# Joint denominators with one reciprocal, and comparisons by a sign function, in a fused attention and expert-filter kernel

**Profile.** How to read it: one execution, slowest core, us unless ns; L and a number is a source line. 1 busy time by engine, 2 the same in 40 slices (tenths; PEclk the granted TensorE clock), 3 DMA queues, 4 the chain that set the end, 5 groups by cost and what they waited for, 6 DMA issues and landing times.

```text
span 340.6 us, 9901 instructions
## 1 busy us (share of the span) xinstructions
PE 303.6 (89%) x3189; PEld 167.7 (49%) x3189; DVE 317.0 (93%) x1394; ACT 264.9 (78%) x448; POOL 274.0 (80%) x527
## 2 busy tenths in 40 slices
PE   7999999979898989898889888898989898988786
PEld 3554564353445444545455444454444545445345
DVE  6799989899999999999999999999999999999681
ACT  3799987986787877787878777878778787877781
POOL 7389886817779898989898988889999989898930
PEclk9999999987999999999999999999999999999999
DMA  4766666236112121213040403030302130000001
GB/s 123 214 168 179 180 173 168 78 90 99 52 45 63 36 83 31 82 32 101 12 110 5 112 3 112 3 111 18 97 27 84 28 88 18 3 19 2 19 17 31
DMA packets 45887, 24.82 MB, mean 73 GB/s; under 512 B 5452, under 2 KB 45708, under 8 KB 45836
## 3 DMA queue, kind: packets, MB, share of 16 engines
q1 hardware_dynamic: 45836, 24.20, 26.3%
HBM read 15.54 MB, written 8.39 MB: 70 GB/s over the span
## 4 chain that ended last, share of the span: by engine, by line
PE 52%; ACT 20%; DVE 12%; issue 11%; POOL 5%; ACTq 0%; POOLq 0%; DVEq 0%
PE bank L716 11%; PE bank L745 7%; PE SJ L696 6%; PE bank L738 5%; ACT Eb L466 4%; PE SI L655 4%; ACT s_sb L389 3%; DVE top L1079 3%; DVE negm L1053 3%; PE bank L773 2%; PE bank L774 2%; ACT onT L449 2%; DVE r_sb L1102 2%; ACT Osb L436 2%; PE SI L569 2%
## 5 line engine op out<-in xcount | busy, mean ns | idle before, releaser
L1053 DVE TENSOR_REDUCE negm<-SI 128x4 f32<-128x1024 f32 x128 | 153.1, 1208 | 1.3 <-PE SI L655 1.2
L466 ACT ACTIVATE Eb<-SJ 128x1024 f32<-128x1024 f32 x117 | 119.5, 1021 | 18.1 <-PE SJ L696 18.1
L716 PE MATMUL bank<-Eb,vhat 128*18 128x256 f32 x1024 | 67.8, 382 | 11.2 <-ACT s_sb L389 10.3
L696 PE MATMUL SJ<-QS,KS 50*128 50x256 bf16 x484 | 48.3, 276 | 7.1 <-ACT Eb L466 7.1
L1355 POOL TENSOR_TENSOR prod<-r_sb,a 128x1024 f32<-128x1024 f32 x28 | 53.5, 1912 | 0.0
L655 PE MATMUL SI<-KS,QS 48*128 48x256 bf16 x512 | 51.0, 274 | 0.0
L1079 DVE MAX8 top<-s_sb 128x8 f32<-128x32 f32 x480 | 47.5, 177 | 3.4 <-ACT s_sb L389 3.3
L716 PEld LDWEIGHTS bank<-Eb,vhat 128*18 128x18 f32 x1024 | 24.1, 97 | 37.6 <-ACT s_sb L389 14.2
L1102 DVE MATCH_REPLACE8 r_sb<-top,s_sb 128x36 f32<-128x36 f32 x240 | 40.5, 181 | 0.0
L655 PEld LDWEIGHTS SI<-KS,QS 48*128 48x128 bf16 x512 | 21.1, 95 | 26.9 <-issue 21.1
L745 PE MATMUL bank<-cst,prod 128*128 128x128 f32 x240 | 32.8, 280 | 0.0
(11 more groups left out here) (220 smaller groups left out, 627.3 us busy)
## 6 DMA issues: line engine op xcount, KB each, us to landing
qk_parts<-parts SPq DMA_DIRECT2D x48, 128.0 KB, 2.4
QS<-qk_parts SPq DMA_DIRECT2D x32, 96.0 KB
KS<-qk_parts SPq DMA_DIRECT2D x32, 96.0 KB
x_sb<-L_attn_x SPq DMA_DIRECT2D x8, 256.0 KB, 3.8
QS<-qk_parts SPq DMA_DIRECT2D x32, 64.0 KB
KS<-qk_parts SPq DMA_DIRECT2D x32, 64.0 KB
out<-ysb SPq DMA_DIRECT2D x16, 128.0 KB, 2.1
QS<-qk_parts SPq DMA_DIRECT2D x32, 32.0 KB
```

Source lines behind the costliest of these rows:

```text
L466: A(Eb[:, n % 4, :], SJ[:, :], ACT.Exp).then_inc(s["ex"], 1)
L696: last = mm(second(n)[:, (e * BT + t) * S:(e * BT + t + 1) * S], KS[r, b % RING, pr, t * P:(t + 1) * P], QS[r, b % RING, pr, :], start=Tru ...
L716: last = mm(psO[32 * c:32 * c + 2 * VC, (q % 2) * S:(q % 2 + 1) * S], vhat[:, v0:v0 + 2 * VC], Eb[:, (2 * g + c // 2) % 4, e0:e0 + S], sta ...
L1053: V.tensor_reduce(negm[:, bb % 2, :, :, pr].rearrange("p t e -> p e t"), SI[slot % 2][:, :].rearrange("p (e t j) -> p e t j", e=2, j=S), a ...
```

**Timings so far.**

| What | Value |
|---|---|
| median of 3 runs | 342.13 us (341.92 to 342.89) |
| profiled execution, its own time | 342.56 us |
| its span in the trace | 340.6 us |
| PE (TensorE matmul) busy | 303.6 us, 89% |
| DVE (VectorE) busy | 317.0 us, 93% |
| ACT (ScalarE) busy | 264.9 us, 78% |
| POOL (GpSimd) busy | 274.0 us, 80% |
| chain that ended last | PE 52%, ACT 20%, DVE 12%, issue 11%, POOL 5% |

**Task.**

```python
ts0, ti0 = top_k(s0, 4)              # s0, s1: 32 key scores of each head and token
ts1, ti1 = top_k(s1, 4)
comb_s = (ts0[..., :, None] + ts1[..., None, :]).reshape(B, S, H, 16)
comb_i = (ti0[..., :, None] * 32 + ti1[..., None, :]).reshape(B, S, H, 16)
top_s, pos = top_k(comb_s, 16)
idx = take_along_axis(comb_i, pos, axis=-1)     # expert table of 128 rows; indices are clamped
w = softmax(top_s, axis=-1)
eh = gelu(einsum('bshkd,bsd->bshk', down[idx], x), approximate=False)
out = einsum('bshko,bshk->bso', up[idx], eh * w)
```

**Change tried.**

- VectorE no longer sums the four best exponentials and takes 32 reciprocals (16 heads and tiles, 2 denominators) in slot 6. GpSimd sums them in two additions and multiplies the two denominators; VectorE takes 16 reciprocals of the products, at the end of slot 7.
- GpSimd's two comparisons (is greater, is equal) become one Sign over both on ScalarE in slot 5, and for the ties 1 minus the square of it, two further ScalarE operations in slot 6.
- ScalarE's exponential of the filter scores is two: 12 of 44 columns at the start of slot 5, the other 32 at the end of slot 6.
- From the second batch on, ScalarE's affine of the filter features moves from slot 6 to slot 3.
- For the last batch the comparisons stay on VectorE, which multiplies the denominators itself; the exponential is split there too.

```diff
@@ storage
-        cmp = sb("cmp", [P, NH, TOP, TOP]); cm2 = sb("cm2", [P, NH, TOP, 2])
-        ties = sb("ties", [P, NH, 6]); rank = sb("rank", [P, 4, NH, TOP])
+        order = sb("order", [P, NH, TOP * TOP + 6]); cm2 = sb("cm2", [P, NH, TOP, 2])
+        cmp = order[:, :, 0:TOP * TOP].rearrange("p h (i j) -> p h i j", j=TOP)
+        ties = order[:, :, TOP * TOP:]
+        both, over = dinv[:, :, 0], dinv[:, :, 1]
@@ ScalarE, slot loop
+                if k == 5 and 0 <= b < B:
+                    act.wait_ge(s["zs"], b + 1)
+                    A(z_sb[:, :, NK:ZW], z_sb[:, :, NK:ZW], ACT.Exp).then_inc(s["ze"], 1)
...
+                if k == 5 and 0 <= b < B:
+                    act.wait_ge(s["tie"], b + 1)
+                    A(order[:, :, :], order[:, :, :], ACT.Sign).then_inc(s["sg"], 1)
+                if k == 6 and 0 <= b < B:
+                    act.wait_ge(s["sg"], b + 1)
+                    A(ties, ties, ACT.Square).then_inc(s["eq2"], 1)
...
-                if k == 6 and slot < NPAIR * B:
+                if slot < NPAIR * B and k == (6 if slot < 8 else FEAT):
                     A(fb, fb, ACT.Identity, bias=bnv[:, 8:9], scale=bnv[:, 7:8]).then_inc(s["ff"], 1)
...
-                if k == 5 and 0 <= b < B:
+                if k == 6 and 0 <= b < B:
+                    act.wait_ge(s["eq2"], b + 1)
+                    A(ties, ties, ACT.Identity, bias=one, scale=-1.0).then_inc(s["eq"], 1)
                     act.wait_ge(s["z"], b + 1)
-                    A(z_sb[:, :, :], z_sb[:, :, :], ACT.Exp).then_inc(s["ze"], 1)
+                    A(z_sb[:, :, 0:NK], z_sb[:, :, 0:NK], ACT.Exp).then_inc(s["z1e"], 1)
@@ VectorE, slot loop
-                if k == 6 and 0 <= b < B:
-                    dve.wait_ge(s["ze"], b + 1)
...
-                    V.tensor_reduce(den[:, :, :], z_sb[:, :, NK + TOP:ZW].rearrange("p h (a k) -> p h a k", a=2),
-                                    axis=AX, op=ALU.add).then_inc(s["fd"], 1)
-                    dve.wait_ge(s["fd"], b + 1)
-                    V.reciprocal(dinv[:, :, :], den[:, :, :]).then_inc(s["fe"], 1)
...
+                if k == 7 and 0 <= b < B:
+                    dve.wait_ge(s["fp"], b + 1)
...
+                    V.reciprocal(dd[:, :], both).then_inc(s["fe"], 1)
@@ GpSimd, slot loop, k == 3
-                    pool.wait_ge(s["cmp"], 2 * b + 1)
-                    V.tensor_scalar(cmp[:, :, :, :], cmp[:, :, :, :], 0.0, None, ALU.is_gt).then_inc(s["cmp"], 1)
-                    pool.wait_ge(s["tie"], 2 * b + 1)
-                    V.tensor_scalar(ties[:, :, :], ties[:, :, :], 0.0, None, ALU.is_equal).then_inc(s["tie"], 1)
-                    pool.wait_ge(s["cmp"], 2 * b + 2)
+                    sums = cm2[:, :, 0:2, :]
+                    best_z = z_sb[:, :, NK + TOP:ZW].rearrange("p h (a k) -> p h a k", a=2)
+                    pool.wait_ge(s["ze"], b + 1)
+                    TT(sums, best_z[:, :, :, 0:2], best_z[:, :, :, 2:4], ALU.add).then_inc(s["ds"], 1)
+                    pool.wait_ge(s["ds"], b + 1)
+                    TT(den[:, :, :], sums[:, :, :, 0], sums[:, :, :, 1], ALU.add).then_inc(s["fd"], 1)
+                    pool.wait_ge(s["fd"], b + 1)
+                    TT(both, den[:, :, 0], den[:, :, 1], ALU.mult).then_inc(s["fp"], 1)
+                    pool.wait_ge(s["sg"], b + 1)
                     TT(cm2[:, :, :, :], cmp[:, :, :, 0:2], cmp[:, :, :, 2:4], ALU.add).then_inc(s["c2"], 1)
...
-                    pool.wait_ge(s["tie"], 2 * b + 2)
+                    pool.wait_ge(s["eq"], b + 1)
@@ GpSimd, slot loop, k == 7
-                    TT(dd[:, :], dinv[:, :, 0], dinv[:, :, 1], ALU.mult).then_inc(s["dd"], 1)
+                    TT(over, dd[:, :], den[:, :, 1], ALU.mult).then_inc(s["dd"], 1)
...
-                    TT(p0r[:, 2, :], p0r[:, 1, :], dinv[:, :, 0], ALU.mult).then_inc(s["rest"], 1)
+                    TT(p0r[:, 2, :], p0r[:, 1, :], over, ALU.mult).then_inc(s["rest"], 1)
```

More of the change, by code:

```diff
@@ L116, in program @@
         nm = ve
-        eps = sb("eps", [P, 1])
+        eps = sb("eps", [P, 2]); one = eps[:, 1:2]
         vhat = sb("vhat", [P, VC + NT * VT])
@@ L144, in program @@
         den = sb("den", [P, NH, 2]); dinv = sb("dinv", [P, NH, 2])
-        cmp = sb("cmp", [P, NH, TOP, TOP]); cm2 = sb("cm2", [P, NH, TOP, 2])
-        ties = sb("ties", [P, NH, 6]); rank = sb("rank", [P, 4, NH, TOP])
+        order = sb("order", [P, NH, TOP * TOP + 6]); cm2 = sb("cm2", [P, NH, TOP, 2])
+        cmp = order[:, :, 0:TOP * TOP].rearrange("p h (i j) -> p h i j", j=TOP)
+        ties = order[:, :, TOP * TOP:]
+        rank = sb("rank", [P, 4, NH, TOP])
         p0 = sb("p0", [P, NH, TOP]); p0s = sb("p0s", [P, NH, 2]); p0r = sb("p0r", [P, 3, NH])
+        both, over = dinv[:, :, 0], dinv[:, :, 1]
         dd = sb("dd", [P, NH]); a0 = sb("a0", [P, NH, TOP])
@@ L175, in program @@
         FILTER = 2
+        FEAT = 3
         REPLACED = (0, 4, 10, 12, 16)
@@ L342, in deviations @@
                     act.wait_ge(s["eps"], 1)
-                A(sd[:, TC * c:TC * (c + 1)], mv[:, TC * c:TC * (c + 1), 1], ACT.Sqrt, bias=eps[:, :]).then_inc(s["std"], 1)
+                A(sd[:, TC * c:TC * (c + 1)], mv[:, TC * c:TC * (c + 1), 1], ACT.Sqrt, bias=eps[:, 0:1]).then_inc(s["std"], 1)
             def normalise(c):
@@ L532, in _ @@
             weights(N0 + 5)
+            act.wait_ge(s["zs"], B)
+            A(z_sb[:, :, NK:ZW], z_sb[:, :, NK:ZW], ACT.Exp).then_inc(s["ze"], 1)
             act.wait_ge(s["z"], B)
-            A(z_sb[:, :, :], z_sb[:, :, :], ACT.Exp).then_inc(s["ze"], 1)
+            A(z_sb[:, :, 0:NK], z_sb[:, :, 0:NK], ACT.Exp).then_inc(s["z1e"], 1)
             for n in range(N0 + 6, N0 + 9):
@@ L910, in _ @@
             V.memset(onT[:, 0:P // 2], 0.0).then_inc(s["zeros"], 1)
-            V.memset(eps[:, :], LN_EPS).then_inc(s["eps"], 1)
+            V.memset(one, 1.0)
+            V.memset(eps[:, 0:1], LN_EPS).then_inc(s["eps"], 1)
             V.memset(vhat[:, VC + VSPLIT * TC * VT:], 0.0).then_inc(s["vzero2"], 1)
@@ L1080, in _ @@
                     last.then_inc(s["t8"], 1)
-                if k == 6 and 0 <= b < B:
-                    dve.wait_ge(s["ze"], b + 1)
-                    if b >= 1:
-                        dve.wait_ge(s["fa"], b)
-                        dve.wait_ge(s["rest"], b)
-                    V.tensor_reduce(den[:, :, :], z_sb[:, :, NK + TOP:ZW].rearrange("p h (a k) -> p h a k", a=2),
-                                    axis=AX, op=ALU.add).then_inc(s["fd"], 1)
-                    dve.wait_ge(s["fd"], b + 1)
-                    V.reciprocal(dinv[:, :, :], den[:, :, :]).then_inc(s["fe"], 1)
                 if k in (4, 5, 6, 7) and 0 <= b < B:
@@ L1103, in _ @@
                     last.then_inc(s["mr"], 1)
+                if k == 7 and 0 <= b < B:
+                    dve.wait_ge(s["fp"], b + 1)
+                    if b >= 1:
+                        dve.wait_ge(s["fa"], b)
+                        dve.wait_ge(s["rest"], b)
+                    V.reciprocal(dd[:, :], both).then_inc(s["fe"], 1)
                 b = (slot - LAG - 10) // 8
@@ L1112, in _ @@
                 if k == 0 and 0 <= b < B:
-                    dve.wait_ge(s["ze"], b + 1)
+                    dve.wait_ge(s["z1e"], b + 1)
                     dve.wait_ge(s["mr"], 4 * b + 4)
@@ L1164, in _ @@
             V.tensor_tensor(ties[:, :, 5:6], first[:, :, 3:4], first[:, :, 0:1], ALU.subtract).then_inc(s["tie"], 1)
-            dve.wait_ge(s["cmp"], 2 * LB + 1)
+            dve.wait_ge(s["cmp"], 1)
             V.tensor_scalar(cmp[:, :, :, :], cmp[:, :, :, :], 0.0, None, ALU.is_gt).then_inc(s["cmp"], 1)
-            dve.wait_ge(s["tie"], 2 * LB + 1)
+            dve.wait_ge(s["tie"], LB + 1)
             V.tensor_scalar(ties[:, :, :], ties[:, :, :], 0.0, None, ALU.is_equal).then_inc(s["tie"], 1)
-            dve.wait_ge(s["cmp"], 2 * LB + 2)
+            dve.wait_ge(s["cmp"], 2)
             V.tensor_tensor(cm2[:, :, :, :], cmp[:, :, :, 0:2], cmp[:, :, :, 2:4], ALU.add).then_inc(s["c2"], 1)
@@ L1172, in _ @@
             V.tensor_tensor(rank[:, 0, :, :], cm2[:, :, :, 0], cm2[:, :, :, 1], ALU.add).then_inc(s["rk"], 1)
-            dve.wait_ge(s["tie"], 2 * LB + 2)
+            dve.wait_ge(s["tie"], LB + 2)
             for i, (lo, n, at) in enumerate(((1, 3, 0), (2, 2, 3), (3, 1, 5))):
@@ L1181, in _ @@
             dve.wait_ge(s["rest"], LB)
+            dve.wait_ge(s["ze"], B)
             V.tensor_reduce(den[:, :, :], z_sb[:, :, NK + TOP:ZW].rearrange("p h (a k) -> p h a k", a=2),
@@ L1184, in _ @@
             dve.wait_ge(s["fd"], B)
-            V.reciprocal(dinv[:, :, :], den[:, :, :]).then_inc(s["fe"], 1)
+            V.tensor_tensor(both, den[:, :, 0], den[:, :, 1], ALU.mult).then_inc(s["fp"], 1)
+            dve.wait_ge(s["fp"], B)
+            V.reciprocal(dd[:, :], both).then_inc(s["fe"], 1)
             normalised(LB - 1, psM)
@@ L1284, in _ @@
                         pool.wait_ge(s["es"], b)
```

(5 more changed lines are left out.)

**Forecast.** A chain over GpSimd, TensorE and ScalarE to VectorE's first max was taken to end last, so VectorE gains only what it gives up: 0.15 us a batch, about 2 us over 15 batches, giving 340.0 us, range 337.0 to 342.6.

**Effect.** New time over old: 0.9857, so faster.

The changed kernel takes 338.49 us, the median of 4 runs (337.77 to 339.15), against 342.51 us for the kernel before on the same chip (4 runs). The medians are 4.0 us or 1.2% apart; the ratio on record is 0.9857, with a 95% interval of 0.982 to 0.9894, so the kernel is faster by between 1.1% and 1.8%. Of all runs here one was in a slower state, a run of 341.51 us of the kernel with the denominators back on VectorE, and it is left out of that kernel's median.

What follows compares the result with a forecast made beforehand.

Steps and rivals of the forecast that it cites:

- VectorE's relief: Slots 6 and 7: VectorE loses 273 ns and half a 353 ns reciprocal, 0.37 us a batch, not all of it counting.
- GpSimd's rank: GpSimd loses comparisons of 0.85 and 0.46 us, gets sums of about 1.0 us; ends some 0.3 us before the maxima's turn.
- ScalarE's crowded stretch: ScalarE pays about 1.0 us plus 0.2 us, but fills idle time and moves a 0.82 us pass; end about unchanged.
- The other side: Slot 7: square and affine push ScalarE's bias and all behind it by 0.2 us a batch, 345 us; slower, chance 0.14.
- table load: On ScalarE, around each sign: would cost far more than the 0.2 us bias delay, but called improbable.
- The new reciprocal: On VectorE: waits for a product of the denominators that should stand 1.5 us earlier.

**Why the prediction was right in its mechanism and small in its sum.**

The prediction was 340.0 us, some 2 us less than before; measured were 338.5 against 342.5 us, 4.0 us less. The main cause of the 4 us: the chain that led from slot 5 over GpSimd, TensorE and ScalarE to VectorE's first max of the filter scores in slot 2 became 0.25 us shorter in each batch, because the comparisons left GpSimd and ScalarE's exponential of the filter scores was split, and only because both were done. A batch went from 16.25 to 15.98 us. With both kept and the sum and the 32 reciprocals put back on VectorE, a batch took 16.00 us and the kernel 336.6 us, no more than the changed kernel's 338.5. ScalarE's side alone (exponential split, the affine of the filter features moved from slot 6 to slot 3) took 16.27 us a batch; the comparisons left out of GpSimd with nothing in their place took 16.14. Their gains, none and 0.11 us, do not add up to the 0.25 us of both together. Two arms, one over GpSimd and one over ScalarE and TensorE, meet where TensorE transposes the row maxima (the turn of the maxima), and when one is shortened the other still holds it. That affine was never moved alone; in the trace of the kernel before it ended 0.14 us before the next operation of ScalarE could begin, so that it was no part of the gain by itself is argued and not shown. The batch also has a floor at VectorE's own work, 16.00 us before the change, only 0.25 us under where the chain had it.

- **VectorE's relief is worth almost nothing: right.** The prediction put it at 0.37 us a batch and said it could gain only what the chain gives up. It was 0.38 us by the mean durations (273 + 353 - 244 ns); VectorE's wait before the first max doubled, from 0.16 to 0.33 us in one batch of each trace, and with the denominators put back on VectorE the batch was only 0.02 us longer. The three sums on GpSimd that paid for it even cost something: in the trace with them taken out again, loop and way out were 1.0 us shorter, because GpSimd came too late beside VectorE's masking operation in one batch and at the way out. So the joint denominators, which the change is named after, gave none of its gain.
- **GpSimd's rank ends 0.3 us earlier: right, a little small.** Its parts of the maxima came 0.41 us earlier, counted from the reciprocal of slot 5. The three sums begin one after the other within 0.86 us (180.18 to 181.04), where 1.0 us was counted.
- **ScalarE's crowded stretch ends about where it did: this is the mis-sized term.** The prediction let it give the chain about nothing and took 0.15 us for the whole. But the sign of 0.50 us stands where the exponential of 0.79 us stood, ahead of the softmax exponential of slot 6, so that began 0.28 us earlier, counted from VectorE's reciprocal of slot 5, TensorE's turn of the normalised heads too, and ScalarE's bias on them in slot 7, behind square, affine and the second exponential, 0.12 us earlier. With 0.15 us less on TensorE's arm and 0.41 us less on GpSimd's, the turn came 0.26 us earlier, where the prediction counted 0.15 for the whole. With the exponential in one piece behind the sign, a batch took 16.52 us and the kernel 346.9 us, slower than before the change: the order of ScalarE's work decides the sign of the whole.
- **Sum over the kernel.** The 13 intervals of the loop between reciprocals of slot 5 are 3.67 us shorter in sum, the one that leads out of the loop 0.39 us (18.18 to 17.79); the stretch before the first of them was 0.89 us longer in the profiled execution of the changed kernel. How much of that is the change's is not shown: over the traces of all eight kernels this stretch ran from 97.4 to 99.3 us, with different falls of TensorE's granted clock in it. Together that makes the 3.2 us between the spans; the medians are 4.0 us apart. One of the 13 gave 0.42 us (16.91 to 16.49): it has an extra GpSimd memset on the chain.
- **The other side, a bias of slot 7 later by 0.2 us: did not come.** It needs ScalarE to be later there, and it was earlier. No table load surrounds the signs: the trace after has the same 4 as before. The Trainium skill ("ScalarE: Activation LUTs", section "Table sets: the hidden batching unit") counts relu, copy, identity and abs as in every set and does not say which sets hold the sign; this trace shows that the sign needs no load beside the exponential either.
- **The new reciprocal does not wait: right.** The product of the denominators ended at 181.09 us and the reciprocal began at 182.62.

**What to carry to other kernels.**

Where an engine is busy for 93% and still waits once in a loop, find what ends that wait before work is taken from the engine: here 0.38 us of its work could go or stay for 0.02 us a batch, and 0.63 us less made the batch 0.43 us longer, because another engine's operation was hit. Where two chains of waits meet at one instruction, time each edit alone and both together; the parts gained none and 0.11 us a batch, the pair 0.25. And count an operation's place before its length: the same exponential, in one piece in slot 5 or in two around the operation that others wait for, is 16.52 or 15.98 us a batch.

**What the runs showed of the hardware.**

VectorE's masking operation with two inputs (SCALAR_TENSOR_TENSOR, 0.68 us) stretches what GpSimd begins beside it: a cast from 0.21 to 0.64 us, three rank additions from 0.97 to 1.41 us, a product from 0.32 to 0.78 us. What GpSimd had begun before it was not stretched (0.24 us for the second part of the maxima, half of it beside the operation), and in the loop the operation itself took 0.67 to 0.70 us in either case. Outside the loop it took 0.75 and 0.83 us in two traces, beside additions on GpSimd. Where it hits decides the time. Taking 0.6 us a batch from VectorE with nothing else changed moved it onto the cast that the chain needs, and the kernel went from 343.2 to 347.5 us. The kernel before has the same hit in one batch: behind one extra GpSimd memset of 0.20 us the second part of the maxima took 0.77 us, and that batch 16.91 us instead of 16.25; with the comparisons left out GpSimd was early enough, and the same batch took 16.15 us.

Halving a reciprocal from 32 to 16 elements took it from 353 to 244 ns: the 16 elements less saved 109 ns, and two thirds of the cost stayed.

TensorE's granted clock fell behind long waits of TensorE. With the comparisons back on GpSimd it waits 1.69 us in front of the turn of the maxima in the batch shown; behind that the granted clock went from 1.00 to 0.63 and 0.52, for 4 us in all. Of that kernel's 13 batches the seven with a mean granted clock of 0.91 took 18.05 us or more, the six with 1.00 took 17.55 to 17.57. So a longer wait on the chain cost more than its own length, 0.5 us and more in every second batch; why only in every second one is not shown.
